# A graph kernel on one core: the product of x and A moves from A's PSUM bank to a bank of its own

## The chip, the core and the metric

The kernel runs on one core of a Trainium2 chip. The time is device microseconds of one execution. Engines are named as in the profile: PE is TensorE's matmul side, PEld its weight loads, DVE is VectorE, ACT is ScalarE, POOL is GpSimd, SP is SyncE.

## What is computed

For each of 32 samples, x and adj are 256 x 256. H is the incidence (adj != 0), w is adj's first row, and two hypergraph convolutions follow each other with a ReLU and a layer norm between them; the result is added to 2x and normalised again.

```python
def hypergraph_conv(x, adj, W, b):
    H = (adj != 0).astype(x.dtype)
    w = adj.reshape(N, -1)[:, :C]
    xw = jnp.einsum('ncd,hd->nch', x, W)
    Dn = 1 / einsum('nce,ne->nc', H, w);  Be = 1 / H.sum(axis=1)
    m = Be[:, :, None] * jnp.einsum('nce,nch->neh', H, xw)
    return Dn[:, :, None] * jnp.einsum('nce,neh->nch', H, m) + b

h = layer_norm(relu(hypergraph_conv(x, adj, W1, b1)), gamma, beta)
y = hypergraph_conv(h, adj, W2, b2)
out = _layernorm(x + (y + x), axis=-1)
```

## The kernel before

All engines run their own program over the samples, written by hand, with semaphores between them. A slot handles one sample j in its main steps and its neighbours in others. The first slots and the last are unrolled; slots 4 to 29 are a hardware loop of two samples per turn. Every fp32 product is made from a rounded part (`_hi`) and a remainder (`_lo`) with three matmuls.

For a sample, A = H diag(Be) H^T is built once (`build_a`, L367), in the pair of banks `aps`; two more columns beside it give the node weights. ScalarE casts A to `a_hi` (L900), VectorE takes the remainder `a_lo` (L668) and sums the two columns to `node_w` (L686), tile by tile: a_lo 0, node_w 0, a_lo 1, node_w 1. Then P = x^T A (`aggregate_x`, L383) is written over the first bank of `aps`. It becomes `p_hi` (ACT L905) and `p_lo` (DVE L751), the weights of `hidden` (L403).

The order on PE in the slot of sample j is: hidden(j), aggregate_y(j-1), build_a(j+1), transpose_r(j), aggregate_x(j+1), project(j) in two tiles (L438, L443). A wait on PE stands in its queue: all that follows waits too. aggregate_x waits for x_hi, x_lo, a_hi of tile 1, a_lo of tile 0 and node_w of tile 0 before its first matmul, and in the middle for a_lo of tile 1. build_a waits for p_lo of the sample before, since it writes the bank that P lay in.

The order on VectorE in a slot is: edge weight column (L721), v of tile 0 (L579), h, which is the incidence of the sample after next (L709), v of tile 1, two stats of r (L585), the four steps on A above, t_sb 0 (L655), means (L609), r_lo 0 and 1 (L661) with small steps between, t_sb 1, small steps down to rstd, edge_inv (L731) and node_r (L694), y 0 (L680), p_lo (L751), y 1 (L680), shift (L646), node_inv (L700), two stats of t_sb (L590). The order on POOL is: hb_lo (L1011), x_lo (L1019), res (L1028), hb_hi (L996, waits for edge_inv), two small splits (L1002, L1005), y_lo 0 and 1 (L989).

`ts` holds the turned incidence of samples 0 and 1 only (`transpose_h`, L358); that of the others is turned by DMA. `ys` are the two banks of the projection; W2 is turned through them in the slot of sample 0.

Of the kernel before, what the change touches and what calls it, by code (L numbers as in the profile page):

```python
# [35 lines left out]
BF16 = mybir.dt.bfloat16  # L36
AX_X = mybir.AxisListType.X

P = 128
# [5 lines left out]
def hypergraph_resnorm_kernel(nc, x, adj, W1, b1, gamma, beta, W2, b2, out):  # L45
    N, C, DI = x.shape
    DH = W1.shape[0]
    DO = W2.shape[0]
    CT, ET, DT, HT_, OT = C // P, C // P, DI // P, DH // P, DO // P
# [6 lines left out]
    with ExitStack() as ctx:  # L56
# [3 lines left out]
        def bank(name, shape):  # L60
            return ctx.enter_context(nc.psum_tensor(name, shape, F32))

        def sem(name):
            return ctx.enter_context(nc.semaphore(name))
# [85 lines left out]
        ys = [bank(f"ys{t}", [P, 512]) for t in range(2)]  # L150
        aps = bank("aps", [P, CT, 512])
        qs = bank("qs", [P, 512])
        ts = ctx.enter_context(nc.psum_tensor("ts", [P, 1024], BF16))
        z_ps = zr
        r_ps = [b[:, :].rearrange("p (k c) -> p k c", k=2) for b in zr]
        y_ps = [b[:, 0:DO] for b in ys]
        a_ps = aps[:, :, 0:C]
        d_ps = aps[:, :, C:C + 2]
        p_ps = aps[:, 0, :].rearrange("p (k c) -> p k c", k=DT)
        q_ps = qs[:, :].rearrange("p (t o) -> p t o", t=CT)  # L160
        t_ps = ts[:, 0:ET * C].rearrange("p (k c) -> p k c", k=ET)
        w1_ps = zr
        w2_ps = [b[:, :].rearrange("p (k o) -> p k o", k=2) for b in ys]
        wcol_ps = qs[:, DO:DO + ET * N].rearrange("p (k n) -> p k n", k=ET)
# [55 lines left out]
        a_lo_tile = sem("a_lo_tile")  # L220
        node_w_tile = sem("node_w_tile")
# [8 lines left out]
        p_lo_done = sem("p_lo_done")  # L230
# [29 lines left out]
        def ones_(m, j):  # L260

            return 2 * m + (j + 1)

        def tiles(m, j, t):

            return 4 * m + (2 * j + t + 1)
# [9 lines left out]
        def wait(eng, s, value):  # L276

            if not isinstance(value, int) or value > 0:
                eng.wait_ge(s, value)
# [77 lines left out]
        def _(pe):  # L357
# [9 lines left out]
            def build_a(m, j):  # L367

                wait(pe, hb_hi_done, ones_(m, j))
                wait(pe, hb_lo_done, ones_(m, j))  # L370
                wait(pe, edge_w_done, ones_(m, j))
                wait(pe, p_lo_done, ones_(m, j - 1))
                wait(pe, node_w_tile, tiles(m, j - 1, 1))
                for t in range(CT):
                    at = slice(t * P, (t + 1) * P)
                    for k in range(ET):
                        pe.matmul(aps[:, t, 0:C + 2], ht[:, k, at], hb_hi[:, k, 0:C + 2], start=(k == 0),  # L377
                                  stop=False)
                        ins = pe.matmul(a_ps[:, t, :], ht[:, k, at], hb_lo[:, k, :], start=False,  # L379
                                        stop=(k == ET - 1))  # L380
                    ins.then_inc(A_tile, 1)

            def aggregate_x(m, j):  # L383
                wait(pe, x_hi_done, ones_(m, j))
                wait(pe, x_lo_done, ones_(m, j))
                wait(pe, a_hi_tile, tiles(m, j, 1))
                wait(pe, a_lo_tile, tiles(m, j, 0))
                wait(pe, node_w_tile, tiles(m, j, 0))
                n = j % 2
                for k in range(DT):  # L390
                    at = slice(k * P, (k + 1) * P)
                    for t in range(CT):
                        for xx in (x_hi, x_lo):
                            pe.matmul(p_ps[:, k, :], xx[:, t, at], a_hi[n][:, t, :],  # L394
                                      start=(t == 0 and xx is x_hi), stop=False)
                    for t in range(CT):
                        if k == 0 and t == 1:
                            wait(pe, a_lo_tile, tiles(m, j, 1))
                        ins = pe.matmul(p_ps[:, k, :], x_hi[:, t, at], a_lo[n][:, t, :], start=False,  # L399
                                        stop=(t == CT - 1))  # L400
                ins.then_inc(P_done, 1)
# [94 lines left out]
            def slot(m, j):  # L496
                if known(m, j):
                    if number(m, j) == 0:
                        pe.wait_ge(s_w1h, DT)
                        pe.wait_ge(s_w1l, DT)  # L500
                    hidden(m, j)
                if number(m, j) == 0:
                    setup_w2()
                if known(m, j - 1):
                    if number(m, j) == 1:
                        pe.wait_ge(s_bw2, 1)
                    aggregate_y(m, j - 1)
                if known(m, j + 1):
                    build_a(m, j + 1)
                if known(m, j):  # L510
                    transpose_r(m, j)
                if number(m, j) in (-2, -1):
                    transpose_h(m, j + 2)
                if known(m, j + 1):
                    aggregate_x(m, j + 1)
                if number(m, j) == 0:
                    setup_beta()
                    pe.wait_ge(s_w2h, 2)
                    pe.wait_ge(s_w2l, 2)
                if known(m, j):  # L520
                    project(m, j, 0)
                    project(m, j, 1)
# [566 lines left out]
```

## Time and profile before

| | |
|---|---|
| median of 3 runs | 353.56 us (352.82 to 354.12) |
| the profiled execution | 355.8 us, its span 353.9 us |
| TensorE clock granted, mean | 0.994 |
| instructions | 10522 |

The page gives the busy share of each engine, the chain that ended last and the costliest groups. An interval between the starts of the same instruction in consecutive samples is the time of a sample. Durations in the timeline overlap: an instruction can start before the recorded end of the one ahead on its engine, and a line that ends in x4 merges four instructions.

### The profile page before, as it was taken

What the parts mean: (1) busy time and instruction counts of PE and PEld (TensorE: products, weight loads), DVE (VectorE), ACT (ScalarE), POOL (GpSimd) and SP (SyncE); (2) the same over time, 40 slices, a digit from 0 to 9 for tenths busy, and PEclk for the clock granted to TensorE, in tenths of its full rate; (3) what the DMA queues carried; (4) which work ended last, traced back from release to release, by engine and by line L of the source; (5) the groups of instructions that cost most, each with busy time, mean ns of one, the idle gap of its engine ahead of it and who ended that gap; (6) DMA issues with size and microseconds to landing.
All of it is one profiled execution on the core that took longest, in us unless ns stands there. A gap on an engine that the chain in (4) does not pass through costs nothing.

```text
span 353.9 us, 10522 instructions
## 1 busy us (share of the span) xinstructions
PE 334.7 (95%) x2844; PEld 330.1 (93%) x2844; DVE 330.8 (93%) x1082; ACT 247.5 (70%) x588; POOL 213.4 (60%) x268
## 2 busy tenths in 40 slices
PE   3789999999999999999999999999999999999982
PEld 2679999999999999999999999999999999999971
DVE  3899999999999999999999999999999999999984
ACT  4455677777777777777777777777777777777644
POOL 3756555567765555677555557765555677655420
PEclk9999999999999999999999999999999999999997
DMA  7532122433322323333232243322233333210002
GB/s 240 163 76 47 61 75 77 106 106 104 101 64 87 89 74 104 104 104 87 76 76 94 83 104 104 104 75 88 74 90 88 104 104 104 73 60 18 30 32 89
DMA packets 31582, 31.27 MB, mean 88 GB/s; under 512 B 17968, under 2 KB 18640, under 8 KB 31568
## 3 DMA queue, kind: packets, MB, share of 16 engines
q1 hardware_dynamic: 31568, 31.11, 30.9%
q8 instruction: 6, 0.10, 0.1%
q14 instruction: 8, 0.07, 0.1%
HBM read 18.78 MB, written 8.39 MB: 77 GB/s over the span
## 4 chain that ended last, share of the span: by engine, by line
PE 89%; DVE 6%; ACT 1%; issue 1%; DMA 1%; ACTq 0%; DVEq 0%
PE ys L438 16%; PE zr L412 16%; PE aps L394 8%; PE qs L455 8%; PE ys L443 8%; PE zr L417 8%; PE zr L426 7%; PE aps L377 4%; PE aps L379 4%; PE qs L460 4%; PE aps L399 4%; DMA adj_in<-in_adj_dram 1%; DVE r_lo L661 1%; DVE h L709 1%; DVE hb_lo L744 0%
## 5 line engine op out<-in xcount | busy, mean ns | idle before, releaser
L996 POOL TENSOR_TENSOR hb_hi<-ht,edge_inv 128x512 fp32r<-128x512 f32 x32 | 33.3, 1041 | 114.6 <-DVE edge_inv L731 114.6
L883 ACT ACTIVATE r<-v 128x512 f32<-128x512 f32 x64 | 40.5, 633 | 43.5 <-DVE v L579 43.5
L412 PE MATMUL zr<-w_hi,p_hi 128*128 128x256 f32 x256 | 64.5, 277 | 0.8 <-ACT p_hi L905 0.8
L412 PE MATMUL zr<-w_lo,p_hi 128*128 128x256 f32 x256 | 64.4, 276 | 0.0
L438 PE MATMUL ys<-w_hi,r_hi 128*128 128x256 f32 x256 | 61.8, 278 | 0.5 <-ACT r_hi L888 0.5
L438 PE MATMUL ys<-w_lo,r_hi 128*128 128x256 f32 x256 | 61.5, 277 | 0.0
L989 POOL TENSOR_TENSOR y_lo<-y,y_hi 128x256 fp32r<-128x256 f32 x64 | 46.6, 746 | 11.7 <-ACT y_hi L877 11.6
L417 PE MATMUL zr<-w_hi,p_lo 128*128 128x256 f32 x256 | 50.3, 278 | 0.0
L579 DVE SCALAR_TENSOR_TENSOR v<-zr,node_inv,b_all 128x512 f32<-128x512 f32 x64 | 47.4, 741 | 1.9 <-PE zr L417 1.4
L412 PEld LDWEIGHTS zr<-w_hi,p_hi 128*128 128x128 f32 x256 | 48.1, 188 | 0.9 <-issue 0.9
L438 PEld LDWEIGHTS ys<-w_hi,r_hi 128*128 128x128 f32 x256 | 48.1, 188 | 0.8 <-issue 0.8
L438 PEld LDWEIGHTS ys<-w_lo,r_hi 128*128 128x128 f32 x256 | 48.1, 188 | 0.0
L412 PEld LDWEIGHTS zr<-w_lo,p_hi 128*128 128x128 f32 x256 | 48.1, 188 | 0.0
L1019 POOL TENSOR_TENSOR x_lo<-x_in,x_hi 128x512 fp32r<-128x512 f32 x32 | 47.0, 1468 | 0.0
L585 DVE BATCH_NORM_STATS2 st<-r 128x6 f32<-128x512 f32 x64 | 43.9, 686 | 3.1
L877 ACT CAST y_hi<-y 128x256 fp32r<-128x256 f32 x64 | 26.0, 407 | 26.9 <-DVE y L680 26.9
L661 DVE TENSOR_TENSOR r_lo<-zr,r_hi 128x512 fp32r<-128x512 f32 x64 | 42.2, 659 | 0.0
L1028 POOL TENSOR_TENSOR res<-x,b_all 128x512 f32<-128x512 f32 x32 | 41.0, 1282 | 0.0
L888 ACT CAST r_hi<-zr 128x512 fp32r<-128x512 f32 x64 | 34.5, 591 | 9.1 <-PE zr L426 9.1
L443 PE MATMUL ys<-w_hi,r_lo 128*128 128x256 f32 x256 | 40.1, 277 | 0.4 <-DVE r_lo L661 0.2
L417 PEld LDWEIGHTS zr<-w_hi,p_lo 128*128 128x128 f32 x256 | 38.6, 188 | 0.2
L911 ACT ACTIVATE out_sb<-t_sb,shift,rstd 128x256 f32<-128x256 f32 x64 | 34.9, 593 | 2.9 <-DVE shift L646 2.9
(91 smaller groups left out, 991.1 us busy)
## 6 DMA issues: line engine op xcount, KB each, us to landing
adj_in<-in_adj_dram SPq DMA_DIRECT2D x32, 256.0 KB, 2.9
x_in<-in_x_dram SPq DMA_DIRECT2D x32, 256.0 KB, 2.7
out_dram<-out_sb SPq DMA_DIRECT2D x32, 256.0 KB, 2.0
w_in<-in_L_gnn_W_dram SPq DMA_DIRECT2D x2, 512.0 KB, 5.3
h_cols<-h SPq DMA_TRANSPOSE x30, 3.0
gamma_all<-in_L_gnn_gamma_dram SPq DMA_DIRECT2D x1, 256.0 KB, 5.9
b_all<-in_L_gnn_b_dram SPq DMA_DIRECT2D x1, 256.0 KB, 7.8
beta_all<-in_L_gnn_beta_dram SPq DMA_DIRECT2D x1, 256.0 KB, 8.1
```

The costliest lines, as they stand in the source:

```text
L412: pe.matmul(z_ps[t][:, cols], p_hi[:, k, at], w[:, k, cols], start=(k == 0 and w is w1_hi), stop=False)
L417: ins = pe.matmul(z_ps[t][:, cols], p_lo[:, k, at], w1_hi[:, k, cols], start=False, stop=(k == DT - 1))
L438: pe.matmul(y_ps[t], r_hi[:, k, at], w[:, k, :], start=(k == 0 and w is w2_hi), stop=False)
L443: ins = pe.matmul(y_ps[t], r_lo[:, k, at], w2_hi[:, k, :], start=False, stop=(k == HT_ - 1))
L579: dve.scalar_tensor_tensor(v[:, t, :], z_ps[t][:, :], node_inv[j % 2][:, t:t + 1], b1_all[:, :], ALU.mult, ALU.add).then_inc(v_tile, 1)
L585: dve.bn_stats(st[:, t, :], r[:, t, :]).then_inc(st1_tile, 1)
L661: dve.tensor_tensor(r_lo[:, 2 * k:2 * k + 2, :], r_ps[k], r_hi[:, 2 * k:2 * k + 2, :].bitcast(F32), ALU.subtract).then_inc(r_lo_tile, 1)
L883: act.activation(r[:, t, :], v[:, t, :], ACT.Relu).then_inc(r_tile, 1)
L911: act.activation(out_sb[j % 2][:, t, :], t_sb[j % 2][:, t, :], ACT.Identity, bias=shift[:, t:t + 1], scale=rstd[:, CT + t:CT + t + 1]).the ...
L989: pool.tensor_tensor(y_lo[:, t, :], y[:, t, :], y_hi[:, t, :].bitcast(F32), ALU.subtract).then_inc(y_lo_tile, 1)
L1019: pool.tensor_tensor(x_lo[:, :, :], x_in[j % 2][:, :, :], x_hi[:, :, :].bitcast(F32), ALU.subtract).then_inc(x_lo_done, 1)
L1028: pool.tensor_tensor(res[j % 2][:, :, :], x2[:, :, :], b2_all[:, :].unsqueeze(1).broadcast_to([P, CT, DO]), ALU.add).then_inc(res_done, 1)
```

## The change

The bank `ts` goes. A bank `ps` takes its place and P is written there. The turned incidence of samples 0 and 1 is written to the first half of `ys[1]`. build_a waits for a_lo of tile 1 of the sample before instead of for p_lo. aggregate_x no longer waits for node_w, nor for a_lo ahead of its first matmul: the two tiles of a_lo are waited for where they are first used.

```diff
-        ts = ctx.enter_context(nc.psum_tensor("ts", [P, 1024], BF16))
+        ps = bank("ps", [P, 512])
...
-        p_ps = aps[:, 0, :].rearrange("p (k c) -> p k c", k=DT)
+        p_ps = ps[:, :].rearrange("p (k c) -> p k c", k=DT)
...
-        t_ps = ts[:, 0:ET * C].rearrange("p (k c) -> p k c", k=ET)
+        t_ps = ys[1][:, 0:C].bitcast(BF16).rearrange("p (k c) -> p k c", k=ET)
...
-                wait(pe, p_lo_done, ones_(m, j - 1))
+                wait(pe, a_lo_tile, tiles(m, j - 1, 1))
                 wait(pe, node_w_tile, tiles(m, j - 1, 1))
...
                 wait(pe, a_hi_tile, tiles(m, j, 1))
-                wait(pe, a_lo_tile, tiles(m, j, 0))
-                wait(pe, node_w_tile, tiles(m, j, 0))
...
                     for t in range(CT):
-                        if k == 0 and t == 1:
-                            wait(pe, a_lo_tile, tiles(m, j, 1))
+                        if k == 0:
+                            wait(pe, a_lo_tile, tiles(m, j, t))
```

## Rows read from the trace of the kernel before

**Rows 1.** The page, busy time of each engine over the span
```profile
PE 334.7 (95%) x2844; PEld 330.1 (93%) x2844; DVE 330.8 (93%) x1082; ACT 247.5 (70%) x588; POOL 213.4 (60%) x268
```
**Rows 2.** The page, the chain that ended last, by engine
```profile
PE 89%; DVE 6%; ACT 1%; issue 1%; DMA 1%; ACTq 0%; DVEq 0%
```
**Rows 3.** Waits of PE: us in total, times, longest
```profile
PE aps L394 <- DVE node_w L686: 0.3, 1, 0.3
```
**Rows 4.** Timeline of PE: start us, duration us, engine, line, operation, tiles, count
```profile
158.15 0.36 PE L394 MATMUL aps<-a_hi,x_hi 128*128 128x256 f32 x1
158.34 0.28 PE L394 MATMUL aps<-a_hi,x_lo 128*128 128x256 f32 x1
```
**Rows 5.** Timeline of the weight loads at the same place
```profile
158.12 0.19 PEld L394 LDWEIGHTS aps<-a_hi,x_hi 128*128 128x128 f32 x1
```
**Rows 6.** Timeline of DVE, 150 to 172 us
```profile
150.99 0.17 DVE L731 RECIPROCAL edge_inv<-edge_n 128x2 f32<-128x2 f32 x1
...
151.71 0.68 DVE L751 TENSOR_TENSOR p_lo<-aps,p_hi 128x512 fp32r<-128x512 f32 x1
152.41 0.48 DVE L680 SCALAR_TENSOR_TENSOR y<-ys,rstd,beta_w 128x256 f32<-128x256 f32 x1
...
152.87 0.73 DVE L700 SCALAR_TENSOR_TENSOR node_inv<-node_w,node_r 128x2 f32<-128x2 f32 x1
...
154.91 0.65 DVE L709 TENSOR_SCALAR h<-adj_in 128x512 bf16<-128x512 f32 x1
...
157.85 0.15 DVE L686 TENSOR_REDUCE node_w<-aps 128x1 f32<-128x2 f32 x1
...
159.79 0.66 DVE L661 TENSOR_TENSOR r_lo<-zr,r_hi 128x512 fp32r<-128x512 f32 x1
...
161.11 0.17 DVE L731 RECIPROCAL edge_inv<-edge_n 128x2 f32<-128x2 f32 x1
...
171.27 0.17 DVE L731 RECIPROCAL edge_inv<-edge_n 128x2 f32<-128x2 f32 x1
```
**Rows 7.** Timeline of POOL, 150 to 156 us
```profile
151.39 1.04 POOL L996 TENSOR_TENSOR hb_hi<-ht,edge_inv 128x512 fp32r<-128x512 f32 x1 [3.58 <-DVE edge_inv L731]
...
152.84 1.44 POOL L989 TENSOR_TENSOR y_lo<-y,y_hi 128x256 fp32r<-128x256 f32 x2
154.23 1.05 POOL L1011 TENSOR_TENSOR hb_lo<-ht,edge_inv_lo 128x512 fp32r<-128x512 f32 x1
```
**Rows 8.** Timeline of DVE, 211 to 217 us
```profile
211.86 0.17 DVE L731 RECIPROCAL edge_inv<-edge_n 128x2 f32<-128x2 f32 x1
...
213.73 0.15 DVE L700 SCALAR_TENSOR_TENSOR node_inv<-node_w,node_r 128x2 f32<-128x2 f32 x1
...
215.39 1.10 DVE L709 TENSOR_SCALAR h<-adj_in 128x512 bf16<-128x512 f32 x1
```
**Rows 9.** Timeline of POOL, at the same place
```profile
215.17 1.04 POOL L1011 TENSOR_TENSOR hb_lo<-ht,edge_inv_lo 128x512 fp32r<-128x512 f32 x1
```
**Rows 10.** Timeline of PE, projection and first layer
```profile
151.75 0.62 PE L443 MATMUL ys<-w_hi,r_lo 128*128 128x256 f32 x4
...
152.66 0.39 PE L417 MATMUL zr<-w_hi,p_lo 128*128 128x256 f32 x2
...
160.52 0.62 PE L443 MATMUL ys<-w_hi,r_lo 128*128 128x256 f32 x4
```
**Rows 11.** Timeline of ACT, the casts of A
```profile
157.02 0.84 ACT L900 CAST a_hi<-aps 128x256 fp32r<-128x256 f32 x2
```
**Rows 12.** Timeline of DVE, edge_inv elsewhere in the loop
```profile
69.63 0.16 DVE L731 RECIPROCAL edge_inv<-edge_n 128x2 f32<-128x2 f32 x1
...
221.98 0.17 DVE L731 RECIPROCAL edge_inv<-edge_n 128x2 f32<-128x2 f32 x1
...
232.24 0.16 DVE L731 RECIPROCAL edge_inv<-edge_n 128x2 f32<-128x2 f32 x1
...
313.39 0.17 DVE L731 RECIPROCAL edge_inv<-edge_n 128x2 f32<-128x2 f32 x1
```

## The prediction

> **What bounds the kernel now.** I read the page's busy line and chain first. TensorE is busy 95% and VectorE 93% of the span [rows 1], and the chain that ended last is put down to PE for 89% [rows 2]. That suggests "PE decides, so any PE stall taken out is time won". The waits view agrees that PE hardly waits: for node_w it lists 0.3 us, once [rows 3]. Both views miss something, since a matmul that started late but before the modelled end of the one ahead leaves no idle time.
>
> The timeline shows it. In an undisturbed group the matmuls start 0.11 us apart (four last 0.62 us, the last of them alone 0.28) [rows 10], and each weight load starts 0.11 to 0.12 us ahead of its matmul. The first matmul of the product (L394) starts at 158.15 and the second at 158.34, 0.19 us later, and the first one's weight load is at 158.12, only 0.03 us ahead [rows 4, 5]. Something held that load. On VectorE, node_w of tile 0 began at 157.85 and took 0.15 us, so it ended at 158.00 [rows 6]; the load follows 0.12 us later. The loads of all the other loop samples (5 to 30) stand at this same 0.11 to 0.12 us behind their node_w. So in each sample PE is held by VectorE for about 0.07 us, at exactly the wait that the change takes out.
>
> The question is what sets VectorE. One sample takes 10.14 us: edge_inv starts at 150.99, 161.11 and 171.27 [rows 6]. I follow VectorE from one edge_inv to the next and look for a wait on PE:
> - POOL takes over 0.40 us after edge_inv: hb_hi at 151.39, the two small splits, both y_lo from 152.84, hb_lo at 154.23 to 155.28 [rows 7]. After its first row no row has idle time before it.
> - VectorE's node_inv, two elements a partition, takes 0.73 us here (152.87 to 153.60) and ends just after the first of the two y_lo, half of 1.44 us from 152.84, that is 153.56 [rows 6, 7]. Elsewhere the same instruction takes 0.15 us (213.73 in [rows 8]). Here it is held by POOL.
> - h starts at 154.91 and ends at 155.56, which is 0.28 us after hb_lo. I read the same 0.28 us in every loop sample. At 215.39 h starts 0.2 us after hb_lo did and needs 1.10 us, again ending 0.28 us after hb_lo (215.17 + 1.04 = 216.21; h ends 216.49) [rows 8, 9].
> - From there to the next edge_inv, 155.56 to 161.11 (5.55 us), VectorE's instructions follow each other. The one start that PE could delay is a_lo's, by way of a_hi (below).
>
> So there is a ring that leaves PE out: edge_inv, POOL up to hb_lo (150.99 to 155.28, 4.29 us), h, VectorE (155.28 to 161.11, 5.83 us), together 10.12 us; the next turn is 10.16. The second y starts at 152.41, 0.04 us after the matmuls it waits for (151.75 + 0.62 = 152.37) [rows 6, 10]; without that wait it could have started behind p_lo some 0.1 us earlier, as instructions overlap. Here VectorE does wait for PE, but what it loses lies in front of node_inv, which waits for POOL anyway. PE alone is a little quicker: without the 0.07 us its 88 matmuls would need 10.14 - 0.07 = 10.07 us.
>
> **The change part by part.** *Wait on node_w and on a_lo of tile 0 ahead of the product:* removed. Node_w had to be read only because the product overwrote its bank. The held load can start 0.07 us sooner, 31 times, 2.2 us. On PE's path that is the whole effect, and the upper bound of the gain. *The a_lo wait of tile 0* moves behind four matmuls, to about 158.15 + 0.47 = 158.6; a_lo 0 was over by then, since node_w of tile 0, which starts at 157.85, follows it on VectorE's queue [rows 6]. That of tile 1 is met as before, by more than 0.2 us. What is late next at the product's head is a_hi of tile 1, on ScalarE's cast, which ended at 157.02 + 0.84 = 157.86, 0.14 us before node_w did [rows 11]: it leaves nearly all of the 0.07 free.
>
> *Where the 0.07 us goes.* Once ahead, PE meets its other waits on VectorE. r_lo's second half ends at 159.79 + 0.66 = 160.45 [rows 6]; the third matmul of L443 needs it, 0.23 us into that group, with its load 0.11 us ahead, at 160.52 + 0.23 - 0.11 = 160.64 [rows 10]. The load thus stands 0.19 us behind r_lo. At node_w a held load stands 0.12 us behind its releaser, so the cover is 0.07 us. p_lo ends at 151.71 + 0.68 = 152.39 and its load is at 152.66 - 0.11 = 152.55, with 0.04 us of cover. PE can get ahead by some 0.05 us once, not once a sample; then it is held at r_lo or p_lo at VectorE's pace.
>
> *What is won even so.* The loop's pace is (313.39 - 69.63) / 24 = 10.157 us, while the stretch whose turns show only the ring takes 10.14 [rows 6, 12]. The difference comes from turns such as the one at 221.98, 10.26 us against 10.16 at 161.11 [rows 6, 12]: there PE is late, so a_hi and behind it a_lo start late by 0.07 to 0.09 us. I count four of them. With PE ahead these go: 24 x 0.017 = 0.4 us. An earlier second y may also let node_inv in ahead of y_lo in more samples, as at 213.73, where it took 0.15 us [rows 8]. Its turn (211.86 to 221.98) [rows 8, 12] was 10.12 us, as long as its neighbour of the other kind. I put this at 0 to 0.3 us. Sum: 0.4 + 0.15, or 0.55 us.
>
> *build_a's wait* on p_lo becomes one on a_lo of the sample before, a whole sample old: nothing, and hidden() has already waited for that p_lo on the same queue. *The product's own bank:* PE wrote one half of A's pair while VectorE read the other; now a third. Behind the held one, the product's matmuls take 0.28 us [rows 4], as those that share no bank pair with VectorE do, so nothing is to be won; bounds 0 and 0. *Turned incidence in ys:* two uses at the start, over before W2 is turned there: nothing. *One wait more inside the first half of the product:* nearest rows are the waits inside L438 and L443, with no gap beside them, so 0; at most the 0.05 us of an interrupted start, which PE's slack to the ring (10.14 - 10.07) would cover.
>
> The Trainium skill, page "SBUF — State Buffer", section "Who interferes with whom", says that a VectorE instruction with two SBUF inputs and a GpSimd instruction that reads SBUF exclude each other for the whole instruction. By that rule the hold at node_inv is a true one and the ring stands, as the trace's 0.73 us says. If both engines shared the port instead, the ring would be shorter than PE's pace and the sum would be the first rival's 2.2 us.
>
> **The rivals.** *PE decides (18%).* For: the busy shares and the chain [rows 1, 2], and a stall in each sample. Against: the ring closes without PE. Then 31 x 0.07 = 2.2 us come back: 353.6 - 2.2 = 351.4. *The stall only changes its name (7%):* a_hi of tile 1 holds the head as long as node_w did; 353.6. *Slower (7%).* With PE ahead, node_inv slips in before y_lo in every sample. At 213.73 that made hb_lo end later after edge_inv: 211.86 to 216.21 is 4.35 us against 4.29. The following gap before t_sb shrank in return there. If the second sample of each pair has no such gap to give, or neither has, 0.06 us remain 28 times: 1.7 us, 355.3. It decides from where the second y starts early enough that node_inv beats y_lo. *Forecast (68%):* ring-bound, 0.55 us won.
>
> **How the numbers follow.** The profiled execution reads 355.8 us, its span 353.9, so 1.9 us lie around it; less 0.55 it would be 355.25. Against the median of the runs, 353.56, I predict 353.0. The range goes down to the first rival's 351.4 and up to 354.2, a part of the slower case. About 0.5% (1.8 us) is what a measurement can tell from no change. Only most of the first rival's outcomes lie beyond it on the fast side, 16%, and part of the third on the slow side, 6%; the rest, 78%, is no change.
>
> **What would show it.** Right: the product's first matmul is followed by the second after 0.12 us; edge_inv still comes every 10.13 to 10.14 us; h ends 0.28 us after hb_lo; short stalls appear at r_lo's or p_lo's first matmul. Wrong: edge_inv every 10.07 us (PE decides), or the 0.19 us gap still there. The prediction fails if VectorE's stretch after h holds a wait on PE that I took for its own pace.

## The result, and the profile after

The changed kernel takes 352.03 us (median of 6 runs, 351.44 to 352.44) where the kernel before takes 353.62 us on the same chip: 1.6 us less. The ratio on record, here and in every table below, is worked out from the single runs, without executions in the chip's slower state, and is not the quotient of the medians; it is 0.9937 with a 95% interval of 0.9911 to 0.9964, a gain of 2.2 us (1.3 to 3.1). The time lies in the predicted range, but 0.55 us were forecast, and the gain is three to four times that. "Faster by over 0.5%" had been given 16%.

The page of the changed kernel, its engines and the chain:

```profile
span 350.0 us, 10490 instructions
PE 331.5 (95%) x2844; PEld 328.2 (94%) x2844; DVE 328.0 (94%) x1082; ACT 247.3 (71%) x588; POOL 214.6 (61%) x268
PE 90%; DVE 5%; DMA 2%; issue 1%; ACT 1%; SPq 0%; ACTq 0%; DVEq 0%
```

Beside [rows 1, 2] this tells nothing: PE 95% busy before and after. The profiled executions stand 3.9 us apart (spans 353.9 and 350.0), more than the medians. 2.2 us of that lie ahead of the loop: edge_inv of the loop's first sample starts at 69.63 in the one [rows 12] and at 67.42 in the other. A second profile of the kernel before has it at 67.09 (last experiments), so that part belongs to one execution and not to the change. The loop is what to compare. Timeline of DVE, changed kernel, the first and the last edge_inv of 24 turns and two in between:

```profile
67.42 0.17 DVE L729 RECIPROCAL edge_inv<-edge_n 128x2 f32<-128x2 f32 x1
148.17 0.17 DVE L729 RECIPROCAL edge_inv<-edge_n 128x2 f32<-128x2 f32 x1
168.35 0.17 DVE L729 RECIPROCAL edge_inv<-edge_n 128x2 f32<-128x2 f32 x1
309.66 0.17 DVE L729 RECIPROCAL edge_inv<-edge_n 128x2 f32<-128x2 f32 x1
```

(309.66 - 67.42) / 24 = 10.093 us, against 10.157 before. I call this number the pace. Single long turns among the first ten can spoil it, so a second number stands beside it for every kernel below, the settled pace, over the last 14 of the 24 turns: (309.66 - 168.35) / 14 = 10.094 us here and (313.39 - 171.27) / 14 = 10.151 us before [rows 6, 12]. The settled difference is 0.058 us a turn (before rounding), 1.8 us over 31 samples, between the two values for the gain. On PE the first matmul of the product comes every 10.09 to 10.10 us in every turn.

The head of the product, where the wait was. Timeline of PE, changed kernel (before: 158.15 and 158.34 in [rows 4]):

```profile
154.74 0.71 PE L424 MATMUL zr<-ident,r 128*128 128x128 f32 x5
155.21 0.36 PE L392 MATMUL ps<-a_hi,x_hi 128*128 128x256 f32 x1
155.41 0.28 PE L392 MATMUL ps<-a_hi,x_lo 128*128 128x256 f32 x1
```

Its weight loads, and in the second fence those of the kernel before (158.12 stands in [rows 5]):

```profile
154.96 0.25 PEld L424 LDWEIGHTS zr<-ident,r 128*128 128x128 f32 x2
155.18 0.19 PEld L392 LDWEIGHTS ps<-a_hi,x_hi 128*128 128x128 f32 x1
```

```profile
157.19 0.90 PEld L426 LDWEIGHTS zr<-ident,r 128*128 128x128 f32 x8
```

The distance of 0.20 us between the starts of the first two matmuls is still there, with the load still 0.03 us ahead of its matmul. It is how the product starts behind the short transposes, and no sign of a hold. The hold shows one column further: now the product's load starts 0.03 us before the last transposes' loads end (154.96 + 0.25 = 155.21), before it started 0.03 us after (157.19 + 0.90 = 158.09 against 158.12). These 0.06 us are gone, in every sample of the loop.

VectorE around it, timeline of DVE, changed kernel, and below it ScalarE's casts of A:

```profile
150.00 0.15 DVE L698 SCALAR_TENSOR_TENSOR node_inv<-node_w,node_r 128x2 f32<-128x2 f32 x1
...
151.67 1.10 DVE L707 TENSOR_SCALAR h<-adj_in 128x512 bf16<-128x512 f32 x1
...
154.73 0.41 DVE L666 TENSOR_TENSOR a_lo<-aps,a_hi 128x256 fp32r<-128x256 f32 x1
155.06 0.15 DVE L684 TENSOR_REDUCE node_w<-aps 128x1 f32<-128x2 f32 x1
155.12 0.41 DVE L666 TENSOR_TENSOR a_lo<-aps,a_hi 128x256 fp32r<-128x256 f32 x1
155.45 0.15 DVE L684 TENSOR_REDUCE node_w<-aps 128x1 f32<-128x2 f32 x1
155.57 0.48 DVE L653 SCALAR_TENSOR_TENSOR t_sb<-qs,node_inv,res 128x256 f32<-128x256 f32 x1
```

```profile
154.14 0.84 ACT L898 CAST a_hi<-aps 128x256 fp32r<-128x256 f32 x2
```

The load at 155.18 no longer follows node_w of tile 0, which ends at 155.21. node_inv takes 0.15 us in every sample of the loop; in this profile of the kernel before it took over 0.7 in 16 of 25 [rows 6]. The same stretch of two samples before, more rows of the timeline of DVE that [rows 6] is from:

```profile
147.69 0.15 DVE L686 TENSOR_REDUCE node_w<-aps 128x1 f32<-128x2 f32 x1
...
157.53 0.41 DVE L668 TENSOR_TENSOR a_lo<-aps,a_hi 128x256 fp32r<-128x256 f32 x1
...
157.92 0.41 DVE L668 TENSOR_TENSOR a_lo<-aps,a_hi 128x256 fp32r<-128x256 f32 x1
158.25 0.15 DVE L686 TENSOR_REDUCE node_w<-aps 128x1 f32<-128x2 f32 x1
158.44 0.48 DVE L655 SCALAR_TENSOR_TENSOR t_sb<-qs,node_inv,res 128x256 f32<-128x256 f32 x1
```

Between node_w of tile 1 and the start of t_sb lie 0.12 us now (155.45 to 155.57) and lay 0.19 before (158.25 to 158.44). In both kernels t_sb starts 0.58 to 0.61 us after a_hi of tile 1 ends, in every sample of the loop: 154.98 to 155.57 here, 157.86 [rows 11] to 158.44 before.

### The profile page after: what moved, and what is told of

It reads as the page before. It is cut to its first block, busy times and chain, and to the rows that moved or that the text cites. A ratio compares the mean times of both kernels' runs of the same rounds, so it can differ in the third digit from the quotient of the medians.

```text
span 350.0 us, 10490 instructions
## 1 busy us (share of the span) xinstructions
PE 331.5 (95%) x2844; PEld 328.2 (94%) x2844; DVE 328.0 (94%) x1082; ACT 247.3 (71%) x588; POOL 214.6 (61%) x268
## 4 chain that ended last, share of the span: by engine, by line
PE 90%; DVE 5%; DMA 2%; issue 1%; ACT 1%; SPq 0%; ACTq 0%; DVEq 0%
PE ys L436 16%; PE zr L410 16%; PE qs L453 8%; PE ys L441 8%; PE zr L415 8%; PE ps L392 8%; PE zr L424 7%; PE aps L379 4%; PE aps L377 4%; PE qs L458 4%; PE ps L397 4%; DMA w_in<-in_L_gnn_W_dram 2%; DVE r_lo L659 1%; PE zr L472 1%; DVE w_c L554 1%
## 5 line engine op out<-in xcount | busy, mean ns | idle before, releaser
L987 POOL TENSOR_TENSOR y_lo<-y,y_hi 128x256 fp32r<-128x256 f32 x64 | 47.4, 759 | 11.6 <-ACT y_hi L875 11.4
L707 DVE TENSOR_SCALAR h<-adj_in 128x512 bf16<-128x512 f32 x32 | 33.6, 1050 | 3.5 <-DMA adj_in<-in_adj_dram 3.5
```

Source lines behind the costliest of these rows:

```text
L987: pool.tensor_tensor(y_lo[:, t, :], y[:, t, :], y_hi[:, t, :].bitcast(F32), ALU.subtract).then_inc(y_lo_tile, 1)
```

## The experiments

"Before" stands for the kernel before on the same chip in the same set of runs.

### Does PE or VectorE's ring set the pace after the change?

One matmul more in hidden, in the changed kernel, on a result that the next one overwrites:

```diff
+                                if t == 0 and c == 0 and k == 0 and w is w1_hi:
+                                    pe.matmul(z_ps[t][:, cols], p_hi[:, k, at], w[:, k, cols],
+                                              start=True, stop=True)
```

> The changed kernel with the first matmul of hidden issued twice, so PE has 89 matmuls a sample and not 88. If PE decides after the change: 0.113 us more a sample, 10.206 us from one edge_inv to the next, 32 x 0.113 = 3.6 us slower than the changed kernel. If the ring of POOL and VectorE decides with PE just behind it, less than that.

Four matmuls fewer, in the changed kernel (half of the products of P and W1's remainder is left out):

```diff
-                            for w in (w1_hi, w1_lo):
+                            for w in ((w1_hi, w1_lo) if k == 0 else (w1_hi,)):
```

> The changed kernel without the product with w1_lo in the second half of the contraction of hidden: 84 matmuls a sample, 0.45 us less PE work (this part of the first layer's precision is left out). If only PE decides: 9.64 us a sample, 14 us faster. If the ring stands right behind PE, as I hold, the pace stops at the ring's own, which I put at 10.03 to 10.05 us from the shortest stretches seen in the changed kernel: 1.3 to 2 us faster, near 350.3, and PE is held at r_lo, p_lo or the product.

Measured: 355.61 us with one more and 349.33 us with four fewer, where before takes 355.50 (ratios 0.9991 [0.9957, 1.0024] and 0.9785 [0.9709, 0.986]). First and last edge_inv of the loop, timeline of DVE, one matmul more:

```profile
67.69 0.17 DVE L732 RECIPROCAL edge_inv<-edge_n 128x2 f32<-128x2 f32 x1
312.65 0.17 DVE L732 RECIPROCAL edge_inv<-edge_n 128x2 f32<-128x2 f32 x1
```

The same of the kernel with four matmuls fewer:

```profile
68.29 0.16 DVE L729 RECIPROCAL edge_inv<-edge_n 128x2 f32<-128x2 f32 x1
308.08 0.17 DVE L729 RECIPROCAL edge_inv<-edge_n 128x2 f32<-128x2 f32 x1
```

The pace with one more is 244.96 / 24 = 10.207 us (settled 10.207): 10.093 and one matmul's interval of 0.113. So after the change PE decides. With four fewer PE alone would need 10.093 - 0.45 = 9.64 us, but the pace is 239.79 / 24 = 9.991 (settled 9.993). Now the ring decides, and its own pace is 9.99, not the 10.14 of the prediction. The 10.03 to 10.05 us expected of this run were too long as well. PE is held there where the prediction had looked for it. DVE's p_lo, then PE's loads, same kernel:

```profile
158.84 0.68 DVE L749 TENSOR_TENSOR p_lo<-ps,p_hi 128x512 fp32r<-128x512 f32 x1
```

```profile
159.40 0.19 PEld L410 LDWEIGHTS zr<-w_hi,p_hi 128*128 128x128 f32 x1
159.57 0.30 PEld L415 LDWEIGHTS zr<-w_hi,p_lo 128*128 128x128 f32 x2
```

p_lo ends at 159.52 and its load starts 0.05 us later, 0.17 us after the load ahead instead of 0.11. In the changed kernel itself no such step shows. VectorE's and ScalarE's rows of the kernel with four fewer tell where the ring's 0.15 us went:

```profile
155.13 0.41 DVE L666 TENSOR_TENSOR a_lo<-aps,a_hi 128x256 fp32r<-128x256 f32 x1
155.47 0.15 DVE L684 TENSOR_REDUCE node_w<-aps 128x1 f32<-128x2 f32 x1
155.53 0.48 DVE L653 SCALAR_TENSOR_TENSOR t_sb<-qs,node_inv,res 128x256 f32<-128x256 f32 x1
```

```profile
154.00 0.63 ACT L898 CAST a_hi<-aps 128x256 fp32r<-128x256 f32 x2
```

a_hi ends at 154.63, 0.5 us ahead of the a_lo that needs it, and t_sb follows node_w after 0.06 us. In the kernel before it is 0.19 to 0.23 us in 21 of 25 samples and 0.11 or 0.12 in the others. This was therefore no pace of VectorE's own; PE, by way of a_hi of tile 1, was in it. The waits between node_w and t_sb are all in place in both kernels: met early, they leave 0.06 us.

### Which of the removed waits was it, and does the bank matter?

Changed kernel with the wait on node_w back, the bank and the a_lo wait as changed:

```diff
                 wait(pe, a_hi_tile, tiles(m, j, 1))
+                wait(pe, node_w_tile, tiles(m, j, 0))
```

> The changed kernel with one wait back: aggregate_x waits for node_w of tile 0 ahead of its first matmul, while P keeps its own bank and a_lo is waited for where it is used. New theory (PE decides after the change, and what it won is the time at that wait): the 0.19 us gap between the first two matmuls of the product returns, edge_inv comes every 10.14 to 10.16 us again, and the time is that of before, 353.6 us, within 0.3 us. Rival (the separate bank or the turned incidence in ys gave the gain): the time stays at 352.0. My first theory (the ring of POOL and VectorE decides): no difference of its own for the wait beyond some 0.5 us.

Changed kernel with the a_lo wait of tile 0 in front again, without node_w:

```diff
                 wait(pe, a_hi_tile, tiles(m, j, 1))
+                wait(pe, a_lo_tile, tiles(m, j, 0))
...
-                        if k == 0:
-                            wait(pe, a_lo_tile, tiles(m, j, t))
+                        if k == 0 and t == 1:
+                            wait(pe, a_lo_tile, tiles(m, j, 1))
```

> The changed kernel with a_lo of tile 0 waited for ahead of the product's first matmul and a_lo of tile 1 in its middle, as before, but no wait for node_w. a_lo of tile 0 ended some 0.06 us before node_w of tile 0, and PE was held 0.07 us at node_w. New theory: almost no hold remains, 0 to 0.3 us slower than the changed kernel (352.0 to 352.4), so node_w alone carried the gain. Rival (either wait on VectorE is enough, since VectorE's pace decides): as before, 353.6.

The kernel before without that a_lo wait, its node_w wait and P over A kept. Tile 0 of a_lo precedes node_w on VectorE, so that node_w covers it:

```diff
                 wait(pe, a_hi_tile, tiles(m, j, 1))
-                wait(pe, a_lo_tile, tiles(m, j, 0))
                 wait(pe, node_w_tile, tiles(m, j, 0))
```

> The kernel before with P still written over A, and only the wait for a_lo of tile 0 dropped ahead of the product; the wait for node_w of tile 0, which follows that a_lo on VectorE, stays. It is the run with the node_w wait put back, but without the bank of its own. If the bank itself does nothing and the second wait costs 0.06 us in sequence, then the load follows node_w by 0.05 us and not 0.12, the pace is that run's 10.127 us a sample, and the time about 0.7 us below before. If the bank of its own had a part in the gain, the pace stays near 10.157.

| kernel | time, before | ratio | pace | settled pace |
|---|---|---|---|---|
| changed, node_w wait back | 353.10, 355.05 | 0.9948 [0.9927, 0.997] | 10.126 | 10.127 |
| changed, a_lo wait in front | 352.32, 355.05 | 0.9926 [0.9895, 0.9956] | 10.092 | 10.090 |
| before, one wait fewer | 352.92, 354.14 | 0.9964 [0.994, 0.9989] | 10.132 | 10.131 |

The first and the third differ in the bank, in build_a's wait and in where a_lo of tile 0 is waited for, and agree within 0.006 us a turn: the bank of its own brings next to nothing. The first did not come out as I expected: the time is not that of before, and the node_w wait alone costs 10.127 - 10.094 = 0.033 us a turn, the a_lo wait alone nothing, and both in a row 0.058. The other 0.02 to 0.03 is what a second wait adds when it is queued behind one that is just being met. Node_w of tile 0 and the product's load, before with one wait fewer, timelines of DVE and PEld:

```profile
155.51 0.15 DVE L685 TENSOR_REDUCE node_w<-aps 128x1 f32<-128x2 f32 x1
```

```profile
154.76 0.90 PEld L425 LDWEIGHTS zr<-ident,r 128*128 128x128 f32 x8
155.72 0.19 PEld L393 LDWEIGHTS aps<-a_hi,x_hi 128*128 128x128 f32 x1
```

The load is 0.06 us behind node_w's end (155.66), where [rows 5, 6] have 0.12. It starts 0.06 us after the transposes' loads end (155.66), so PE is held. In the samples on either side it starts 0.03 us before they end, as in the changed kernel: with one wait PE is held in every second sample only.

### Can the ring decide at all, and what do POOL's steps weigh?

In either kernel, half of hb_lo, or half of hb_hi from the second sample on, is left out:

```diff
-                pool.tensor_tensor(hb_lo[:, :, :], ht[:, :, :].bitcast(F32),
+                pool.tensor_tensor(hb_lo[:, :, 0:P], ht[:, :, 0:P].bitcast(F32),
...
```

```diff
-                pool.tensor_tensor(hb_hi[:, :, 0:C], ht[:, :, :].bitcast(F32),
+                w = C if number(m, j) == 0 else P
+                pool.tensor_tensor(hb_hi[:, :, 0:w], ht[:, :, 0:w].bitcast(F32),
...
```

> The kernel before, with hb_lo on POOL made for half of its columns only (the other half keeps the first sample's values, so this part of the product is left out). POOL's ring from edge_inv to the end of hb_lo is 0.5 us shorter. If the ring set the pace of the kernel before (my first theory), node_w comes earlier, PE's hold at the product goes, and the pace becomes that of PE, 10.09 us a sample: 1.5 to 2 us faster, about 352. If PE's own path set it and the ring only followed, nothing changes: 353.6.

> The changed kernel with hb_lo on POOL made for half of its columns only (the rest of that product is left out), so the ring is 0.5 us shorter. New theory (PE decides after the change, 10.093 us a sample in every slot): no change, 352.0 within 0.3 us. Rival (the ring of POOL and VectorE, whose turns of 10.08 and 10.11 us average the same 10.093, decides): up to 0.5 us a sample shorter until PE holds it, so below 351.5 us and edge_inv closer than 10.09 us.

> The kernel before, with hb_hi on POOL made for half of its columns from the second sample on (the rest of that product is left out), which takes about 0.5 us of POOL's work out of the ring right behind edge_inv, while hb_lo and x_lo keep their lengths. If the ring decided the kernel before, its pace falls from 10.157 us a sample toward PE's 10.09: 1.5 to 2 us faster. If PE with its wait at node_w decided alone, no change. A third outcome: h comes too late for the port behind hb_lo and waits for x_lo as well, as in the run with half of hb_lo; then about 10.8 us a sample and 20 us slower.

> The changed kernel with hb_hi on POOL made for half of its columns from the second sample on. If PE decides after the change: no change within 0.3 us and 10.09 us a sample. If the ring decides: up to PE's free pace faster. Again, if h misses the gap behind hb_lo, about 20 us slower.

| kernel | time, before | ratio | pace | settled pace |
|---|---|---|---|---|
| before, half hb_lo | 373.31, 355.05 | 1.0525 [1.0496, 1.0553] | 10.853 | 10.854 |
| changed, half hb_lo | 354.42, 355.05 | 0.9992 [0.9963, 1.0021] | 10.142 | 10.094 |
| before, half hb_hi | 353.15, 355.50 | 0.9885 [0.9802, 0.9967] | 10.110 | 10.110 |
| changed, half hb_hi | 352.01, 355.50 | 0.9864 [0.9789, 0.9939] | 10.093 | 10.094 |

In the first pair neither expectation came true. Less work on POOL made the kernel before 18 us slower. Timelines of POOL and DVE, before with half hb_lo:

```profile
159.78 0.62 POOL L1011 TENSOR_TENSOR hb_lo<-ht,edge_inv_lo 128x256 fp32r<-128x256 f32 x1
160.35 1.30 POOL L1019 TENSOR_TENSOR x_lo<-x_in,x_hi 128x512 fp32r<-128x512 f32 x1
```

```profile
160.48 1.46 DVE L709 TENSOR_SCALAR h<-adj_in 128x512 bf16<-128x512 f32 x1
```

Here h begins after the shortened hb_lo (160.40) has ended, so it doesn't get in between hb_lo and x_lo. It lasts through x_lo and ends at 161.94, 1.5 us after hb_lo instead of 0.28, in every sample. This shows that the ring can set the pace, but says nothing on the price of hb_lo in the kernel before. The changed kernel does this in a few of its first ten turns only, which makes its time of 354.42; then it settles at 10.094 us. There hb_lo is 0.4 us shorter and nothing is gained: the changed kernel follows PE.

In the second pair hb_hi is 0.43 us shorter, but not all of this reaches hb_lo. Timeline of POOL, before with half hb_hi:

```profile
151.48 0.74 POOL L989 TENSOR_TENSOR y_lo<-y,y_hi 128x256 fp32r<-128x256 f32 x1
152.45 0.74 POOL L989 TENSOR_TENSOR y_lo<-y,y_hi 128x256 fp32r<-128x256 f32 x1 [0.23 <-ACT y_hi L877]
153.15 1.04 POOL L1012 TENSOR_TENSOR hb_lo<-ht,edge_inv_lo 128x512 fp32r<-128x512 f32 x1
```

Now the second y_lo waits 0.23 us for y_hi on ScalarE, which follows VectorE's second y. From edge_inv (150.06) to hb_lo's end (154.19) it takes 4.13 us instead of 4.29. So some 0.17 us off this part of the ring takes 0.04 us a turn from the kernel before and none from the changed one. In the kernel before, the ring and PE are tied: shortening one gives only a part of what is cut.

### Was it node_inv's place, or the waits ahead of t_sb?

In either kernel, node_inv is moved ahead of the second y, so that it can't meet y_lo:

```diff
-                if known(m, j):
-                    project_out(m, j, 1)
...
+                if known(m, j):
+                    project_out(m, j, 1)
```

> The kernel before with shift and node_inv issued ahead of the second y on VectorE, so that neither has to wait for PE's matmuls behind that y, and y_lo on POOL no longer gets the port ahead of them. If it was PE's late tile that let y_lo in ahead of node_inv and so kept the ring at 10.14 to 10.16 us, the pace falls to about 10.10 to 10.11 (PE still has its two waits at the product): 1 to 1.5 us faster. If that order plays no part, 10.157 stays.

> The same reordering on the changed kernel. PE decides there: 10.093 us a sample and no change of the time within 0.3 us. If the ring still had a part, the pace falls below 10.09.

In either kernel, seven waits of VectorE that stand between node_w of tile 1 and t_sb are moved ahead of a_lo of tile 0:

```diff
+                if early:
+                    early_means(m, j)
+                    if known(m, j - 1):
+                        conv2_waits(m, j - 1, 0)
                 if known(m, j + 1):
                     split_a(m, j + 1, 0)
...
-                    conv2_out(m, j - 1, 0)
+                    conv2_out(m, j - 1, 0, not early)
```

> The kernel before, with VectorE's seven waits between node_w of tile 1 and t_sb of tile 0 (all but the one for its own stats) moved ahead of a_lo of tile 0. New theory: PE's wait for node_w and VectorE's wait for a_hi of tile 1, with the other waits queued behind it, close a loop over two samples, 20.3 us long. With the waits done beforehand t_sb follows node_w of tile 1 by about 0.07 us and not by 0.12 to 0.23, the loop is some 0.25 us shorter, 10.03 us a sample, and PE's own pace decides: 10.09 to 10.10 us, 1.5 to 2 us faster than before. Rival (the ring's pace lies in the port that POOL holds, not in these waits): 10.15 us a sample and no change.

> The same on the changed kernel. There PE does not wait for VectorE at the product, so no loop is closed and PE decides: 10.093 us a sample and no change within 0.3 us, though t_sb follows node_w of tile 1 by 0.07 us. Rival (the ring still decides part of the changed kernel's pace): faster than 10.09 us a sample.

| kernel | time, before | ratio | pace | settled pace |
|---|---|---|---|---|
| before, node_inv early | 353.16, 354.14 | 0.999 [0.9958, 1.0022] | 10.149 | 10.147 |
| changed, node_inv early | 351.69, 354.14 | 0.9941 [0.9913, 0.9969] | 10.096 | 10.093 |
| before, waits hoisted | 353.74, 355.19 | 0.9956 [0.9931, 0.998] | 10.117 | 10.116 |
| changed, waits hoisted | 352.60, 355.19 | 0.9931 [0.9911, 0.9952] | 10.133 | 10.094 |

Node_inv's place isn't it: the settled pace changes by less than 0.005 us, and the 10.10 to 10.11 expected of the first did not come. Hoisting (moving ahead) the waits did part of what was expected of it (10.09 to 10.10). Timeline of DVE, before with the waits hoisted, and ScalarE's casts:

```profile
155.98 0.42 DVE L673 TENSOR_TENSOR a_lo<-aps,a_hi 128x256 fp32r<-128x256 f32 x1
156.45 0.42 DVE L673 TENSOR_TENSOR a_lo<-aps,a_hi 128x256 fp32r<-128x256 f32 x1
156.79 0.15 DVE L691 TENSOR_REDUCE node_w<-aps 128x1 f32<-128x2 f32 x1
156.86 0.48 DVE L660 SCALAR_TENSOR_TENSOR t_sb<-qs,node_inv,res 128x256 f32<-128x256 f32 x1
```

```profile
155.57 0.84 ACT L912 CAST a_hi<-aps 128x256 fp32r<-128x256 f32 x2 [0.26 <-PE aps L379]
```

T_sb now follows node_w after 0.07 us and stands 0.45 us behind a_hi (156.41) instead of 0.58; in the whole loop it is 0.44 to 0.47. So the waits queued there do carry a_hi's lateness into the ring, and 0.035 us a turn is won by moving them. But a_hi still holds a_lo itself: here the second one starts 0.47 us after the first, not 0.39 (157.53 and 157.92 before), and the tie to PE is shortened, not cut. The changed kernel with the waits hoisted gains nothing: 10.094 us settled. Its 10.133 contains one turn of 11.25 us in which h again lasted through x_lo.

### The kernel before once more

> The kernel before, unchanged, for a second profile. In its first profile the third edge_inv of the loop came 2.1 us later than in the changed kernel's. If that lies in the loads at the start of that one execution, this profile starts as the changed kernel's does and its span is near 352; if the change has a part in it (the turned incidence in ys, P in its own bank), the 2 us come again.

354.15 us beside 354.14, with a span of 352.4 us, near the 352 expected. The timeline of DVE, the same kernel as [rows 12] in another execution:

```profile
67.09 0.16 DVE L731 RECIPROCAL edge_inv<-edge_n 128x2 f32<-128x2 f32 x1
97.53 0.16 DVE L731 RECIPROCAL edge_inv<-edge_n 128x2 f32<-128x2 f32 x1
108.75 0.16 DVE L731 RECIPROCAL edge_inv<-edge_n 128x2 f32<-128x2 f32 x1
169.77 0.17 DVE L731 RECIPROCAL edge_inv<-edge_n 128x2 f32<-128x2 f32 x1
311.89 0.16 DVE L731 RECIPROCAL edge_inv<-edge_n 128x2 f32<-128x2 f32 x1
```

The loop starts at 67.09, near the 67.42 of the changed kernel. The pace of this execution is 10.20 us, as it has one turn of 11.22 us (97.53 to 108.75). In that one h started at 102.40, after hb_lo had ended at 101.80, and shared its time with x_lo:

```profile
100.76 1.04 POOL L1011 TENSOR_TENSOR hb_lo<-ht,edge_inv_lo 128x512 fp32r<-128x512 f32 x1
101.76 1.29 POOL L1019 TENSOR_TENSOR x_lo<-x_in,x_hi 128x512 fp32r<-128x512 f32 x1
102.40 0.93 DVE L709 TENSOR_SCALAR h<-adj_in 128x512 bf16<-128x512 f32 x1
```

The settled pace is (311.89 - 169.77) / 14 = 10.151 us, the same as in the first profile. So the kernel before has one settled pace. The six kernels in which PE decides with its 88 matmuls settle between 10.090 and 10.094 us, so that differences of 0.01 us between settled paces can be read. The two executions reach it in different ways: here the turns alternate between 10.10 and 10.20 us, and node_inv takes 0.15 us in every sample of the loop, where the first profile has over 0.7 in 16 of 25. That node_inv is held by y_lo or not thus changes nothing either.

## Why the prediction was wrong, point by point

**PE is held at node_w in each sample, by about 0.07 us: right.** 0.058 us a turn came back. The evidence was half wrong: the distance between the load and node_w's end (0.12 us) is the hold's mark, the 0.19 us between the starts of the first two matmuls is not.

**"So there is a ring that leaves PE out": this step failed.** Its segments are measured rightly: h still ends 0.28 us behind hb_lo, and edge_inv to hb_lo's end takes 4.31 us (148.17 to 152.48). The fault is in the last of them, "VectorE's instructions follow each other". The prediction looked for PE at a_lo's start only. In that stretch stood the 0.19 us between node_w of tile 1 and t_sb that I took for VectorE's pace. They depend on a_hi of tile 1, thus on PE's last matmul of build_a, and this on when PE got past the held product. With PE well ahead the stretch has 0.06 us there and the ring takes 9.99 us. The 0.15 us by which 10.14 was too long is nearly all this gap. The prediction had named the sign ("a wait on PE that I took for its own pace") without looking for it.

The stretches of a turn show it, as means over the 14 settled turns (us, each from the profile of its kernel):

| kernel | edge_inv to hb_lo's end | to h's end | to t_sb | to edge_inv | sum |
|---|---|---|---|---|---|
| before | 4.29 | 0.29 | 2.90 | 2.67 | 10.151 |
| changed | 4.32 | 0.29 | 2.81 | 2.67 | 10.094 |
| changed, four matmuls fewer | 4.29 | 0.28 | 2.76 | 2.66 | 9.993 |
| before, half hb_lo | 3.90 | 1.54 | 2.75 | 2.66 | 10.854 |
| changed, half hb_lo | 3.89 | 0.28 | 3.25 | 2.67 | 10.094 |
| before, half hb_hi | 4.13 | 0.29 | 3.03 | 2.67 | 10.110 |
| before, waits hoisted | 4.31 | 0.27 | 2.86 | 2.67 | 10.116 |

The columns for hb_lo and h change by what was left out there and by h's late start; the stretch from h to t_sb takes up the rest. Two kernels are paced by VectorE and POOL alone: the one with four matmuls fewer, and before with half hb_lo, where PE waits some 0.7 us at the product in each sample. In these two the stretch is 2.75 or 2.76 us, VectorE's own time. In all others it is longer, and the 0.4 us saved at hb_lo in the changed kernel reappears there whole. In all others, too, t_sb starts 0.58 to 0.61 us after a_hi of tile 1 ends (0.44 to 0.47 in before with the waits hoisted); in the two it starts 0.8 to 0.9 us after.

**What closed the loop.** It runs over two samples. By the rows of before: node_w of tile 0 at 147.69 holds the product; all that PE does until the next build_a stands behind it; a_hi then ends at 157.86 [rows 11] and t_sb starts at 158.44, 10.75 us after that node_w. From there to edge_inv are 2.67 us, to hb_lo's end 4.29 (taken from the turn ahead), to h's end 0.28, to the next node_w 2.29 (155.56 to 157.85). The sum is 20.28 us for two samples, or 10.14 for one. Like the ring's, this sum would come out as two turns in any case and proves nothing by itself. What shows the loop is that neither engine alone sets the pace: PE's own is 10.094 us, the ring's 9.99, and the kernel before takes 10.151. Two of its links were changed by themselves: with the waits on PE removed the pace falls to PE's own, and with the waits ahead of t_sb moved it falls by 0.035 us.

What is left above PE's own pace, 0.02 us in the kernel before with the waits hoisted or with half of hb_hi, seems to be a shorter loop inside one sample. In every second sample of these two kernels a_lo of tile 0 starts some 0.1 us later behind the stats of r than in the kernel before, as it waits for a_hi of tile 0, and the load of the product stands no further behind the start of a_hi of tile 0 than 1.01 and 1.05 us by turns (up to 1.11 before). The links would be build_a, a_hi 0, a_lo 0, node_w 0, product. This is read from the traces and not tested.

**"PE can get ahead by some 0.05 us once": wrong for the same reason.** As PE gets ahead, a_hi and t_sb and so r_lo and p_lo come earlier too. No hold appears at r_lo or p_lo in the changed kernel.

**The first rival, PE decides (18%): right in mechanism and nearly in size.** It was priced at 0.07 us in 31 samples, 2.2 us, and a time of 351.4. Measured are 0.058 us a turn, 1.8 us over 31 at that rate, 1.6 us between the medians and 2.2 us by the ratio (1.3 to 3.1), at 352.03. PE's own pace is 10.094, not 10.07. Its "against", that the ring closes without PE, was the step that failed.

**The two shares put down as 0.4 and 0.15 us** (turns with a late a_hi; node_inv ahead of y_lo). The late turns are gone, but as part of the above. Node_inv does run ahead of y_lo in every sample now, and early or late it changes nothing.

**The bank, the waits of build_a, the a_lo wait moved: nothing, as said**, with one addition. Beside another wait that is met last, the a_lo wait was worth 0.02 to 0.03 us; alone in front it costs none. The 0.05 us that the prediction put as the most an interrupted start could cost stand in no row. In the changed kernel the matmul behind the a_lo wait starts 0.12 us after the one ahead (155.64, 155.76), as elsewhere.

**Slower (7%): did not come.** Node_inv does run ahead of y_lo in every sample and hb_lo's end comes 4.32 us after edge_inv instead of 4.29, but PE decides, and the stretch before t_sb takes this up. The rule cited ahead of the rivals, from the Trainium skill, page "SBUF — State Buffer", section "Who interferes with whom", calls the shared port pair an exclusive lock. By that rule node_inv, with two inputs in SBUF, waits for y_lo, and the trace agrees: 0.73 us instead of 0.15. H behaves in the same way: 1.46 us where it meets x_lo. The ports were read rightly, and still they did not set the pace.

## What to carry to other kernels

A sum of segments that equals the time of a turn doesn't prove that the ring it runs through decides: small gaps inside a segment may belong to another engine, so each gap of 0.1 us and more has to be traced to its releaser first, a wait queued ahead of the instruction included. The same gap in a run where the other engine is well ahead tells whose it is. Where two engines are both 94% busy, look for the cycle that runs through both over more than one sample. Adding one matmul and taking four out told in two runs which engine decides and what the other one's pace is. And a pace over the whole loop mixes single long turns with the settled ones; compare the settled ones.

## What the runs showed of the hardware that had not been expected

- A wait that is queued behind one just being met costs time of its own: the load follows node_w's end by 0.12 us with two waits in a row and by 0.06 with one; t_sb starts 0.58 to 0.61 us after a_hi's end with all waits between them and 0.44 to 0.47 with seven of them moved. Met early, the same waits cost nothing: t_sb follows node_w by 0.06 us in the kernel with four matmuls fewer.
- To get in between two instructions of POOL, VectorE's h seems to have to wait already when the first ends. An h that comes 0.1 us after hb_lo's end lasts through x_lo and ends 1.2 us later. Leaving out half of hb_lo cost 18 us in this way, and a single turn of 11.22 us shows that the kernel before is near that edge too.
- The first matmul after the transposes takes 0.36 us and the second starts 0.19 to 0.21 us after it, with or without a hold.
